# Attention and mixture of experts on one core: a later start for every second batch of row sends

**Profiler page.** The page is one execution under the profiler, slowest core; times in us unless marked ns, Lnnn a source line. Parts: engine busy times, 40 slices in busy tenths (PEclk is TensorE's granted clock), DMA queues, the critical chain, the costliest instruction groups (busy, mean ns, idle before and its releaser), DMA issues.

```text
span 658.9 us, 11617 instructions
## 1 busy us (share of the span) xinstructions
PE 482.0 (73%) x3088; PEld 357.3 (54%) x3089; DVE 342.9 (52%) x1022; ACT 206.7 (31%) x610; POOL 371.6 (56%) x324
## 2 busy tenths in 40 slices
PE   3997886686977684730055799989999998999503
PEld 3985564353535353420022488777877877787303
DVE  6867887555556543620013255555555555555216
ACT  3444562131314040100000054444444444434200
POOL 6640011727273737577710078888888888888800
PEclk9997996757676656866559899999999999999755
DMA  6258040352126315534447157788887878884065
GB/s 205 69 189 305 4 144 4 87 194 82 32 78 205 85 35 162 180 92 122 127 131 176 46 95 141 134 140 145 141 143 139 143 138 142 142 141 98 6 190 205
DMA packets 64793, 82.94 MB, mean 126 GB/s; under 512 B 14273, under 2 KB 53825, under 8 KB 64757
## 3 DMA queue, kind: packets, MB, share of 16 engines
q1 hardware_dynamic: 37556, 54.51, 27.2%
q0 software_dynamic: 27200, 27.98, 24.9%
HBM read 42.67 MB, written 43.93 MB: 131 GB/s over the span
## 4 chain that ended last, share of the span: by engine, by line
issue 27%; PE 21%; another core or an unknown queue 14%; DVE 14%; DMA 12%; POOL 8%; ACT 3%; POOLq 1%; SPq 0%; DVEq 0%; ACTq 0%
DMA sums<-ysb,tin 10%; POOL sums L383 6%; PE ps L970 3%; PE ps L880 3%; PE ps L805 2%; PE ps L980 2%; DMA fin<-sums 2%; DVE prob L589 2%; DVE rden L615 2%; PE ps L913 2%; PE ps L923 2%; PE ps L906 1%; PE ps L859 1%; DVE nm L580 1%
## 5 line engine op out<-in xcount | busy, mean ns | idle before, releaser
L383 POOL DMA_INDIRECT sums<-ysb,tin x132 | 205.0, 1553 | 89.2 <-ACT ysb L502 52.1
L363 POOL DMA_INDIRECT slots<-xr,dest x128 | 127.7, 997 | 56.0 <-issue 36.7
L1044 PE MATMUL ps<-w_all,hts 128*128 x528 | 136.7, 381 | 9.0 <-DVE act_t L760 5.1
L1044 PEld LDWEIGHTS ps<-w_all,hts 128*128 128x128 f32 x528 | 99.1, 190 | 26.4 <-issue 13.2
L751 DVE COPY hts<-ps 128x256 f32<-128x256 f32 x132 | 55.9, 424 | 69.5 <-PE ps L1035 46.1
L1058 PE MATMUL ps<-w_all,ats 128*128 x264 | 84.9, 404 | 0.0
L502 ACT ACTIVATE ysb<-ps 128x256 f32<-128x256 f32 x132 | 50.7, 384 | 107.9 <-DMA sums<-ysb,tin 100.0
L358 POOL TENSOR_TENSOR rstd<-ve,cst 100x1 f32<-100x1 f32 x16 | 9.1, 568 | 90.7 <-DVE ve L606 90.7
L760 DVE SCALAR_TENSOR_TENSOR act_t<-opened_t,tin,ps 128x128 f32<-128x128 f32 x132 | 45.9, 348 | 21.0 <-issue 10.6
L880 PE MATMUL ps<-cst,prob 100*100 100x100 f32 x256 | 40.7, 304 | 18.8 <-ACT prob L422 8.0
L1035 PE MATMUL ps<-cst,tin 128*128 128x128 f32 x264 | 50.8, 275 | 2.4 <-issue 2.0
(11 more groups left out here) (155 smaller groups left out, 690.1 us busy)
## 6 DMA issues: line engine op xcount, KB each, us to landing
tin<-slots SPq DMA_DIRECT2D x132, 144.5 KB
w_all<-w_exp SPq DMA_DIRECT2D x3, 2304.0 KB
fin<-sums SPq DMA_DIRECT2D x12, 400.0 KB
slots<-pad SPq DMA_DIRECT2D x33, 144.5 KB, 2.3
sums<-pad SPq DMA_DIRECT2D x2, 1664.0 KB, 8.6
w_all<-w_exp SPq DMA_DIRECT2D x1, 2688.0 KB
sums<-ysb,tin POOLq DMA_INDIRECT x132
slots<-xr,dest POOLq DMA_INDIRECT x128
```

The lines of the kernel that those rows point to most:

```text
L363: pool.indirect_dma_start(slots[:], bass.IndirectOffsetOnAxis(ap=dest[:, B % XR, r:r + 1], axis=0), xr[:, B % XR, :], None).then_inc(rows_ ...
L383: pool.indirect_dma_start(sums[j % NSUM][:], bass.IndirectOffsetOnAxis(ap=tin[:, j % RING, ID:ID + 1].bitcast(U32), axis=0), ysb[:, j % YR ...
L1044: last = t.matmul(ps[:, 2 + s % 2, 0:2 * FI].rearrange("p (t n) -> p t n", t=2), hts[:, s % 2, k, :], w[:, k], start=(k == 0), stop=(k == ...
```

**Old kernel.**

- median of three runs: 663.58 us (659.6 to 666.15)
- profiled execution: its time, its span: 660.7 us, 658.9 us
- busy: PE, DVE, ACT, POOL: 482.0, 342.9, 206.7, 371.6 us
- 128 row sends (line 363): busy, mean, first and last start: 127.7 us, 997 ns, 113.4 and 331.7 us
- 132 sends that add to the sums (line 383): busy, mean: 205.0 us, 1553 ns
- first of those adds: starts at 381.54 us

**Computes.**

```python
x = x + xattn(layernorm(x), ctx, Wq, bq, Wk, bk, Wv, bv, Wo, bo)   # 16 heads of 16, causal
h = layernorm(x)
scores = sigmoid(h @ gate_w.T)
...                                                # 8 groups of 4 experts, best 4 groups
tki = top_k(masked, 8)[1]                          # 8 experts for each row
tkw = 2.5 * normalised(take_along_axis(scores, tki))
g = silu(einsum("th,eih->tei", h, w_gate)); u = einsum("th,eih->tei", h, w_up)
routed = einsum("tei,ehi->th", g * u * combine, w_down)
out = x + routed + (silu(h @ sh_gate.T) * (h @ sh_up.T)) @ sh_down.T
```

**Patch.** Before the second batch of a pair is sent, Pool also waits until PE has ended the values of batch B + 8. That holds for batches 1, 3, 5 and 7, which wait for the values of batches 8, 10, 12 and 14 (`pv_psum` of 9, 11, 13 and 15); from batch 8 on nothing is changed.

```diff
             def rows_to_experts(B):
                 pool.wait_ge(dest_ready, B // 2 + 1)
+
+                if B % 2 and B + 8 <= NB:
+                    pool.wait_ge(pv_psum, B + 8)
                 for r in range(TOPK):
                     pool.indirect_dma_start(slots[:], bass.IndirectOffsetOnAxis(ap=dest[:, B % XR, r:r + 1], axis=0),
                                             xr[:, B % XR, :], None).then_inc(rows_out[B % XR], 16)
```

**Estimate beforehand.** The prediction took Pool's sends and the attention's chain to alternate where the change acts. About 2.5 us for the pairs plus 0.4 us four times, taken as 4, on 663.6 gave 667.6 us; it predicted 667.5 us, range 656 to 676.

**Outcome.** The edit hardly moved the run time (+0.38%).

Over 34 executions of each, the changed kernel takes a median of 659.58 us (656.87 to 664.61), the kernel before 659.4 us (650.96 to 666.15). The ratio is 1.0038, with a 95% interval of 1.0020 to 1.0057: slower by about 0.4%, or 2.5 us. The ratio leaves out executions over 1.5% above the fastest of their kernel, which are 13 of the kernel before, whose fastest is 650.96 us, and none of the changed one. The medians over all 34 differ by 0.2 us only, so a loss of 2.5 us is not settled by these times. The profiled execution took 660.57 us, its span is 658.7 us.

The account below looks back on a forecast made before the run.

Parts of the forecast that it names:

- That the other engines hardly move during a pair's 16 sends: In a pair's stretch of 16 Pool sends, the other engines hardly move; ACT sat 16.65 us until 201.46 us.
- That the second batch's sends would be wholly on the path, with the next rstd behind them: Third pair, rstd to rstd: DVE waits behind 10.1 us of sends, giving 19.3 us, 1.5 us more than 17.8.
- That two pairs lose 1.5 us and two lose nothing, about 2.5 us in all: Four pairs: two like the third, losing 1.5 us, two like the second, losing nothing; about 2.5 us.
- That coming free a second time costs 0.4 us in each pair, 1.6 us: In each of the four pairs, engines come free a second time, an estimated 0.4 us four times.
- That all of the 4 us moves the last sends, and with them the expert stage and the end: Behind the four pairs: the whole loss moves the last sends and the expert stage, 663.6 + 4 = 667.6 us.
- The number itself: Whole kernel: a predicted time of 667.5 us, with a range of 656 to 676 us.
- That the time would stay within 1%: Whole kernel: the case of a time within 1% of the kernel before, chance 0.47.
- The strongest way to the other side: Shorter send stretches free ACT early, each pair saves 2 to 3 us, about 654 us; faster by over 1%: 0.22.

**Why the prediction was wrong in its time and right in its mechanism.**

The main cause of the outcome: the second batch's eight sends cost about their own length, 10 us, at each place inside a pair where they were tried, so splitting a stretch of 16 sends only changed the wait in which that cost appears. Before the change ACT stood up to 17.5 us with no releaser in the profile, 66.8 us in four pairs. After it ACT's wait in the third pair was 8 us shorter, but the eight sends then stood ahead of the rstd for which DVE waited 12.02 us, 50.0 us in four pairs.

Two runs show that the cost is that of the sends. With the second batches taken out of the first four pairs and sent at the end, a pair shrank from 32.9 to 22.1 us, and the sends still ended at 330.57 us against 332.73 us. With the zeroing of a spare tile in their place (11 us of Pool without DMAs) a pair took 25.5 us. So Pool's time and order account for 3.4 of the 10.8 us, and the sends for the rest. PE's granted clock over these pairs was 0.63 before, 0.77 with the second batches taken out and 0.71 with the zeroing; how much of the rest is the lower clock was not separated. Wherever the sends stood, a pair took its sends and another 12 to 13.6 us, more only with the zeroing:

| kernel | pair, us | its sends, us | rest, us |
|---|---|---|---|
| before | 32.9 | 20.3 | 12.6 |
| the change | 33.8 | 20.2 | 13.6 |
| the change, rstd ahead of the second batch | 33.2 | 20.5 | 12.7 |
| before, second batches sent last | 22.1 | 10.1 | 12.0 |
| the same, with 11 us of zeroing in their place | 25.5 | 10.1 | 15.4 |

(A pair is the mean from its first send to that of the next; for the third line over three stretches.)

- *That the other engines hardly move during a pair's 16 sends.* Right for ACT, and for PE in the second eight; not for DVE in the first eight. In the third pair before the change DVE was busy 8.90 of 10.08 us during the first eight sends (39 instructions, the routing of the next pair), and 1.77 of 10.14 us during the second eight. PE issued 76 and 17 products in them, and 108 in the 10.41 us behind them. What the first eight sends cost a pair was not tried.
- *That the second batch's sends would be wholly on the path, with the next rstd behind them.* Right, and the trace shows it: DVE waited 12.02 us for that rstd in the third pair, 50.0 us over all four. From rstd to rstd in the third pair I put 1 us until the engines are free, 8.0 to the end of the values, 10.1 of sends and 0.2 to rstd, 19.3 us. Measured were 1.7 us until ACT was released, 6.9 to the end of the values, 0.9 until the next send, 10.1 of sends and 0.1 to rstd, together 19.7 us.
- *That two pairs lose 1.5 us and two lose nothing, about 2.5 us in all* (the sum as it stands is 3.0). Too low. From rstd to rstd the pairs changed by +1.6, -0.5, +1.9 and +2.1 us, 5.0 us together. The sum rested on the second and the third pair alone.
- *That coming free a second time costs 0.4 us in each pair, 1.6 us.* Not seen: from rstd to the next pair's first send passed 4.6, 3.9, 3.6 and 3.6 us before, and 3.6 us in all four pairs after, 1.2 us less. The two errors cancel by luck: the four pairs cost 3.8 us, and I had said about 4.
- *That all of the 4 us moves the last sends, and with them the expert stage and the end.* This step failed; it put what is won back behind the four pairs at nothing, without a reason. Counted from the first send, the loss is 3.8 us at the fifth pair, 2.9 at the last six batches, 2.7 at the end of the sends and 1.8 at the first add. The ratio over the executions says 2.5 us (1.3 to 3.8), the medians 0.2 us. The fifth pair, where the change does not act, took 25.9 us from its first send before and 25.0 us after: Pool's wait of 1.50 us for DVE ahead of its second rstd fell away.

  Before, then after, Pool's rstd there:

  ```profile
  267.67 0.57 POOL L358 TENSOR_TENSOR rstd<-ve,cst 100x1 f32<-100x1 f32 x1 [1.50 <-DVE ve L606]
  ...
  270.55 0.58 POOL L358 TENSOR_TENSOR rstd<-ve,cst 100x1 f32<-100x1 f32 x1
  ```

  Another 0.9 us fell away between the last send and the first add (48.8 and 47.9 us; PE's granted clock in this stretch was 0.81 and 0.86, and no run shows whether the change set that). Whether part of the loss stays behind the adds is open: the stretch from the last add to the end took 33.5 us before, 30.6 us after, and 30.1 to 31.3 us in the three experiments, all with the same code there.
- *The number itself.* 667.5 us stood on 663.58 us, the median of three executions. Over 34 the kernel before takes 659.4 us, so 4.2 of the 7.9 us by which I missed lie in the starting point, and the other 3.7 in the change itself: 4 us forecast, 0.2 us by the medians. That the time would stay within 1% was the likeliest case, and it came.
- *The strongest way to the other side*, that shorter stretches hold the engines for less than their length, so that each pair saves 2 to 3 us: ACT was indeed freed earlier, 8.61 us after its last work instead of 16.65, but only because the sends paused. Its stop was about as long as the sends in each case, and nothing was saved.

A rival explanation was that eight sends alone are nearly free and that only an rstd behind them costs the gain. The kernel before speaks against it: DVE waited there 1.3 us at most for any rstd, Pool sat idle 6.73 us ahead of the one behind the third pair's second batch, and yet a pair shrank by 10.8 us when these sends were taken out. Moving the second batch behind the next rstd brought no gain (661.99 us against 661.5 us, ratio 1.0035, 0.9980 to 1.0089), but does not settle it: the rstd after that one then stood behind all 16 sends, and DVE stood idle 19.3 us ahead of the instructions that need it, in three pairs. In the changed kernel, how much the second eight sends would hold the engines if no rstd stood behind them is not shown.

**What to carry to other kernels.**

When one engine's stretch of work stops all the others, first find out whether the stop goes with the length of that work or with its place: take a part of it away to the end of the program and see whether the stage shrinks by that part's length. Then put other work of the same engine in its place, to tell the work from the engine's time. If the stage shrinks by the part's length, as here by 10.8 us for 10.1 us of sends, expect no gain from splitting or moving it within the stage; whether fewer or shorter sends would help was not tried. A wait that changes its name in the list of waits (97.6 us of unknown end before; 25.2 us of that kind and 50.0 us for rstd after) is not a wait that was saved.

**What was not expected of the hardware.**

Indirect sends of 100 rows, one every 1.3 us, went with stops of ACT of up to 17.5 us and of DVE of up to 10.4 us with no releaser that the profile shows, and PE went on only in groups of two to four matrix products every 1.43 us; 11 us of zeroing on the same engine added nothing to ACT's stops. Timeline of PE before the change, during the third pair's second batch and, in the last line, behind it:

```profile
194.30 1.20 PE L859 MATMUL ps<-k,q 32*100 32x200 f32 x3 [0.22 <-issue]
...
195.73 1.20 PE L859 MATMUL ps<-k,q 32*100 32x200 f32 x4 [0.23 <-issue]
...
197.16 1.00 PE L859 MATMUL ps<-k,q 32*100 32x200 f32 x4 [0.23 <-issue]
...
211.25 0.94 PE L859 MATMUL ps<-k,q 32*100 32x200 f32 x16
```

Beside the sends the 16 products of this line took 6.5 us (192.86 to 199.39 us), at a granted clock of 0.50. Outside the sends all 16 took 0.94 us at a clock of 1.00 (211.25 us), and 1.67 us at 0.50 (at 192.16 us in the run with rstd ahead of the second batch), so the clock accounts for little of it. The slow pace does not set in at once: after the change the same 16 products took 0.94 us at 202.63 us, 0.85 us after the second batch's first send had started. DVE's routing ran on beside the first eight sends of a pair. What the engines lack meanwhile was not tried. The Trainium skill, in "Runtime: NRT & Kernel Launch", section "Instruction fetch mechanics", says that an engine's instructions are refilled in blocks of 16 KiB through a DMA queue, and that the cost of passing a block's border is mostly hidden. Queues of the page after the change (packets, MB, share of 16 engines):

```profile
q0 software_dynamic: 27200, 27.98, 24.7%
q8 instruction: 19, 0.31, 0.2%
q14 instruction: 17, 0.14, 0.1%
```

On q8, 0.31 MB in 19 packets are some 16 KB each, so the size agrees with the trace; those on q14 are some 8 KB. That the stops are such refills, waiting behind the sends, the trace of the kernel before does not bear out: between 186 and 203 us, in which ACT's stop of 16.65 us ended and PE went on in its small groups, no instruction packet moved at all. The queues of that stretch are these two, the row sends and the weight loads:

```profile
q0 software_dynamic: 676, 1.22, 25.9%
q1 hardware_dynamic: 318, 0.98, 18.2%
```
